# Leading units in another order, kept weight blocks and earlier X transfers in a macaron layer

### What does this kernel compute?

```python
def ffn(x):      # w12: 8192 x 4096, w3: 4096 x 4096
    x12 = einsum('bsk,mk->bsm', x, w12) + b12
    x1, x2 = split(x12, 2, axis=-1)
    return einsum('bsm,nm->bsn', silu(x1) * x2, w3) + b3
def attn(x):     # Wq 4096 x 4096, Wk and Wv 4096 x 1024, 32 heads over 8 kv heads
    q, k, v = rope(x @ Wq), rope(x @ Wk), repeat(x @ Wv)
    scores = einsum('bshd,bstd->bsht', q, k) / sqrt(D)   # over heads of one token
    return einsum('bsht,bstd->bshd', softmax(scores), v) @ Wo
x = x + 0.5 * ffn(layernorm(x))      # x: 4 x 2048 x 4096, float32
x = x + attn(layernorm(x))
x = x + 0.5 * ffn(layernorm(x))
```

### What does the change do?

Leading units run in the order 2, 3, ..., lead-1, 0, 1. Units 0 and 1 use a block loaded under the key "a", which stays in its buffer for units 7 and 5 or 6 of groups 0 and 1. The result of leading unit 0 stays in its buffer ZB1 instead of being read back. VectorE normalises block C ahead of the weight sums of the first unit 5, and the stores of D and C come after leading units 2 and 4 in order of execution instead of after groups lead-5 and lead-3. The gate's last column of C12 is written straight into X's buffer, the other 7,680 columns of which are loaded once the last matmul and the store before are done. Each load of a stored sum `s` waits for its own store and not for the last.

```diff
--- before.py
+++ after.py
@@ -19,6 +19,16 @@
 
 
 LEAD = {"w12A": 9, "w3A": 5, "qkv": 9, "wo": 5, "w12C": 9, "w3C": 5}
+
+KEPT = 2
+
+
+def lead_order(n):
+    return list(range(KEPT, n)) + list(range(KEPT))
+
+
+def lead_key(j):
+    return ("a" if j < KEPT else "e", j)
 
 
 XBLOCK = ((0, (0, 0)), (2, (0, 1)), (3, (1, 1)), (4, (1, 0)))
@@ -81,9 +91,9 @@
         p.stat = p.kind == "res" and p is not projs[-1]
         p.units, p.blocks, p.loads = [], [], []
         p.lead = LEAD[p.name]
-        for j in range(p.lead):
+        for n0, j in enumerate(lead_order(p.lead)):
             u = Unit()
-            u.i, u.j, u.g = 1, j, 0
+            u.i, u.j, u.g, u.n0 = 1, j, 0, n0
             p.units.append(u)
         for j in range(p.J):
             for i in (5, 7, 6, 4) if j < p.lead else (5, 1, 7, 6, 4):
@@ -100,10 +110,10 @@
 
         third = "s1" if p.again else "c"
         trio = (third, "d", "a") if not p.again else (third, "a", "d")
-        for j in range(p.lead):
-            p.loads.append(("e", j))
-            if j in (4, 5):
-                p.loads.append((trio[j - 4], 0))
+        for n0, j in enumerate(lead_order(p.lead)):
+            p.loads.append(lead_key(j))
+            if n0 in (5, 6):
+                p.loads.append((trio[0 if n0 == 5 else trio.index("d")], 0))
         for j in range(p.J):
             p.loads += [(b, j) for b in trio if (b, j) not in p.loads]
         for j in range(p.J):
...
@@ -163,12 +173,14 @@
                 p.U[q] = n["U"]
 
         p.st1, p.st4, p.ld1 = {}, {}, {}
-        for j in range(p.lead):
+        for j in lead_order(p.lead):
             zst[p.at[(1, j)].zb] += 1
             p.st1[j] = zst[p.at[(1, j)].zb]
         p.stlead = zst[ZB6]
         for j in range(p.J):
-            if j < p.lead:
+            if j == 0:
+                pass
+            elif j < p.lead:
                 zld[ZB1] += 1
                 p.ld1[j] = zld[ZB1]
             else:
...
@@ -358,6 +371,10 @@
 
         def gbuf(b, k):
             return fin[:, 512 * (2 * k + b.y):512 * (2 * k + b.y) + 512]
+
+        def gout(b):
+
+            return block4(2)[:, 7680:8192] if b.direct else gbuf(b, 2)
 
         mu, rs = fin[:, 0:1024], fin[:, 1024:2048]
         var = [wl2[1][:, 0:1024].bitcast(F32), wl2[1][:, 1024:2048].bitcast(F32)]
...
@@ -665,8 +682,8 @@
                         g.wait_ge(mm, q.at[(3, i)].mm1)
                 dst, done = raw[p.slot[(b, j)]][:, :], wr[p.slot[(b, j)]]
                 if b in ("s", "s1"):
-                    if j == 0 and not p.again:
-                        g.wait_ge(s2st, 16 * p.ns2)
+                    if not p.again:
+                        g.wait_ge(s2st, 16 * p.s2[j])
                     g.dma_start(out=dst, in_=s2d[p.s2name][j]).then_inc(done, 16)
                 else:
                     g.dma_start(out=dst, in_=wsrc[p.name][j, blkno[b]]).then_inc(done, 16)
@@ -719,10 +736,6 @@
                 for q, p in enumerate(projs):
                     if p.mid:
                         o = projs[q - 1]
-                        sy.wait_ge(mm, o.nmm)
-                        sy.wait_ge(yst[0], 16 * o.yst[0])
-                        sy.wait_ge(yst[1], 16 * o.yst[1])
-                        sy.dma_start(out=block4(2), in_=xn[p.name][0, 1]).then_inc(xl[2], 16)
                     elif not p.ln:
                         o = projs[q - 1]
                         sy.wait_ge(mm, o.nmm)
@@ -755,8 +768,10 @@
                                         "p (k c n) -> p k c n", k=2, c=8)[:, :, b.j]
                                 ).then_inc(rld[b.r], 16)
 
-                        if p.mid and v is not None and v.g == 0 and v.j == 1:
+                        if p.mid and v is not None and v.g == 0 and v.n0 == 1:
+                            c1 = o.by[o.at[(2, o.J - 1)].s][0]
                             sy.wait_ge(dX, p.dxT3r)
+                            sy.wait_ge(yst[c1.y], 16 * c1.yst)
                             sy.dma_start(out=block4(4), in_=xn[p.name][0, 0]
                                          ).then_inc(xl[4], 16)
                         if p.kind == "gate" and s == p.n1 + 5:
@@ -787,24 +802,21 @@
                             sy.wait_ge(aev, v.ev1)
                             sy.dma_start(out=p1d[p.name][v.j], in_=zb[v.zb][:, :]
                                          ).then_inc(zst[v.zb], 16)
-                            if p.ln and v.g == 0 and v.j == p.lead - 5:
+                            if p.ln and v.g == 0 and v.n0 == 2:
 
                                 sy.wait_ge(dX, p.dxD)
                                 sy.dma_start(out=xn[p.name][1, 1], in_=block4(3)
                                              ).then_inc(xst[0], 16)
-                            if p.ln and v.g == 0 and v.j == p.lead - 3:
+                            if p.ln and v.g == 0 and v.n0 == 4:
 
                                 sy.wait_ge(dX, p.dxC)
                                 sy.dma_start(out=xn[p.name][1, 0], in_=block4(4)
                                              ).then_inc(xst[1], 16)
-                        if v is not None and v.i == 5 and v.j < p.lead:
-
-                            if v.j:
-                                sy.wait_ge(zst[ZB1], 16 * p.st4[v.j - 1])
-                            else:
-                                for o in (1, 2):
-                                    w = p.at[(1, p.lead - o)]
-                                    sy.wait_ge(zst[w.zb], 16 * p.st1[w.j])
+                        if v is not None and v.i == 5 and 0 < v.j < p.lead:
+
+                            sy.wait_ge(zst[ZB1], 16 * p.st4[v.j - 1])
+                            if v.j == 1:
+                                sy.wait_ge(zst[ZB6], 16 * p.stlead)
                             sy.dma_start(out=zb[ZB1][:, :], in_=p1d[p.name][v.j]
                                          ).then_inc(zld[ZB1], 16)
                         if u is not None and u.i == 6 and not p.again:
@@ -844,12 +856,20 @@
                                             "p (t c) -> p t c", t=2)
                                     ).then_inc(zst[b.zb], 16)
                         elif p.kind == "gate":
+                            if s == nu + 1:
+                                o = projs[q + 1]
+                                d1 = p.by[p.at[(3, p.J - 2)].s][0]
+                                sy.wait_ge(mm, p.nmm)
+                                sy.wait_ge(yst[d1.y], 16 * d1.yst)
+                                sy.dma_start(out=block4(2)[:, 0:7680],
+                                             in_=xn[o.name][0, 1][:, 0:7680]
+                                             ).then_inc(xl[2], 16)
                             for b in p.by.get(s - 3, []):
                                 sy.wait_ge(dF, b.F)
                                 sy.dma_start(
                                     out=gatedst[p.name][b.h, b.T].rearrange(
                                         "p (k c n) -> p k c n", k=2, c=8)[:, b.j % 2, b.j // 2],
-                                    in_=gbuf(b, 2)
+                                    in_=gout(b)
                                 ).then_inc(yst[b.y], 16)
                         else:
                             for b in p.by.get(s - 2, []):
@@ -943,14 +963,13 @@
                         u = p.units[s]
                         W = wsrc_of(p, u)
                         g0 = s == 0
-                        if u.j == 0:
-
-                            if u.i == 1:
-                                if p.ln:
-                                    t.wait_ge(dX, p.dxA)
-                                else:
-                                    t.wait_ge(xl[0], 16 * p.xl[0])
-                            elif u.i == 5:
+                        if g0:
+                            if p.ln:
+                                t.wait_ge(dX, p.dxA)
+                            else:
+                                t.wait_ge(xl[0], 16 * p.xl[0])
+                        if u.j == 0 and u.g:
+                            if u.i == 5:
                                 t.wait_ge(dX, p.dxT1)
                             elif u.i == 4:
                                 t.wait_ge(dX, p.dxT4)
...
@@ -1274,13 +1297,13 @@
                 if u.i == 6:
                     z1, z5, z7 = zb[ZB1], zb[(ZB5A, ZB5B)[j % 2]], zb[ZB7]
                     v.wait_ge(dZ, u.Z)
-                    if j < p.lead:
+                    if 0 < j < p.lead:
                         v.wait_ge(zld[ZB1], 16 * p.ld1[j])
                     else:
                         v.wait_ge(aev, p.at[(1, j)].ev1)
                     v.tensor_add(z[:, :], z1[:, :], z[:, :]).then_inc(dU, 1)
                     v.wait_ge(dU, p.U[("U2", j)])
-                    if j >= p.lead:
+                    if j == 0 or j >= p.lead:
                         v.wait_ge(zst[ZB1], 16 * p.st1[j])
                     v.tensor_add(z1[:, :], z[:, :], z5[:, :]).then_inc(dU, 1)
```

(25 more changed lines are left out.)

### Where does the old version spend its time?

The page is one execution under the profiler, slowest core; times in us unless marked ns, Lnnn a source line. Parts: engine busy times, 40 slices in busy tenths (PEclk is TensorE's granted clock), DMA queues, the critical chain, the costliest instruction groups (busy, mean ns, idle before and its releaser), DMA issues.

```text
span 3983.5 us, 70855 instructions; the slowest of 8 cores (3925.7 to 3983.5 us)
## 1 busy us (share of the span) xinstructions
PE 3302.3 (83%) x25184; PEld 2390.8 (60%) x25184; DVE 2495.3 (63%) x2987; ACT 1412.9 (35%) x3171; POOL 229.3 (6%) x466
## 2 busy tenths in 40 slices
PE   5899998796897847999865699784899998989987
PEld 1477666674665615776754366561577666766666
DVE  2677666675656646776645476664666556857667
ACT  3144333452333412333323133341244334543333
POOL 0000000000000000000001000000000000000000
PEclk8899999998998968999985799897899999999998
DMA  9888877898998998997995899899766558888789
GB/s 150 184 180 179 164 153 200 221 209 176 202 204 225 256 177 182 198 198 183 227 200 167 206 204 212 225 241 179 181 145 151 121 122 240 203 205 203 190 233 264
DMA packets 227670, 772.83 MB, mean 194 GB/s; under 512 B 20224, under 2 KB 77568, under 8 KB 166912
## 3 DMA queue, kind: packets, MB, share of 16 engines
q0 software_dynamic: 57312, 425.85, 57.1%
q1 hardware_dynamic: 170016, 342.46, 26.5%
HBM read 915.13 MB, written 182.45 MB: 276 GB/s over the span
## 4 chain that ended last, share of the span: by engine, by line
PE 41%; DMA 31%; DVE 16%; issue 7%; ACT 4%; SPq 1%; DVEq 0%; ACTq 0%; POOL 0%; another core or an unknown queue 0%; POOLq 0%
PE bk L887 28%; PE bk L983 11%; DMA x<-xs 4%; DMA raw<-w 4%; DMA xn_w3A<-fin 2%; DMA raw<-wqkv 2%; DVE wsum L1238 2%; DMA xn_w3C<-fin 1%; DMA s_w3A<-raw 1%; ACT fin L1191 1%; DMA xs<-qd 1%; DMA xs<-xin 1%; DVE raw L1247 1%; DMA zb<-u_w3A 1%; DMA qd<-zb 1%
## 5 line engine op out<-in xcount | busy, mean ns | idle before, releaser
L983 PE MATMUL bk<-xs,raw 128*128 128x512 f16 x4352 | 993.1, 388 | 210.0 <-DVE xs L1370 68.0
L887 PE MATMUL bk<-xs,raw 128*128 128x256 f16 x5904 | 761.5, 281 | 191.6 <-DVE wlb L1212 112.1
L983 PEld LDWEIGHTS bk<-xs,raw 128*128 128x128 f16 x4352 | 432.4, 100 | 734.6 <-issue 266.2
L887 PEld LDWEIGHTS bk<-xs,raw 128*128 128x128 f16 x5904 | 588.9, 101 | 291.6 <-issue 207.2
L887 PE MATMUL bk<-xs,wlb 128*128 128x256 f16 x5440 | 664.4, 275 | 87.8 <-ACT e1b L1159 63.4
L887 PE MATMUL bk<-xs,wla 128*128 128x256 f16 x5440 | 667.9, 276 | 66.6 <-ACT e1a L1159 32.8
L887 PEld LDWEIGHTS bk<-xs,wlb 128*128 128x128 f16 x5440 | 532.1, 99 | 177.2 <-issue 107.5
L887 PEld LDWEIGHTS bk<-xs,wla 128*128 128x128 f16 x5440 | 533.0, 99 | 162.0 <-issue 90.6
L887 PE MATMUL bk<-xs,wsum 128*128 128x256 f16 x2256 | 279.2, 274 | 1.9 <-DVE wlb L1212 1.9
L1238 DVE TENSOR_TENSOR wsum<-raw 128x4096 f16<-128x4096 f16 x44 | 100.9, 2292 | 280.4 <-PE bk L887 205.3
L1177 ACT ACTIVATE zb<-bk 128x512 f16<-128x512 f32 x120 | 71.6, 597 | 565.3 <-PE bk L983 412.3
(11 more groups left out here) (134 smaller groups left out, 3560.2 us busy)
## 6 DMA issues: line engine op xcount, KB each, us to landing
raw<-w POOLq DMA_DIRECT2D x196, 1024.0 KB, 10.9
raw<-wqkv POOLq DMA_DIRECT2D x57, 1024.0 KB, 12.7
raw<-s_w12A POOLq DMA_DIRECT2D x48, 1024.0 KB, 7.1
raw<-wo POOLq DMA_DIRECT2D x37, 1024.0 KB, 13.2
raw<-s_w3A POOLq DMA_DIRECT2D x24, 1024.0 KB, 10.0
s_w12A<-raw SPq DMA_DIRECT2D x16, 1024.0 KB, 7.3
x<-fin SPq DMA_DIRECT2D x32, 512.0 KB, 14.8
x<-xs SPq DMA_DIRECT2D x32, 512.0 KB, 13.5
```

The costliest lines, as they stand in the source:

```text
L887: r = t.matmul(ps, wt[:, woff + 128 * c:woff + 128 * c + 128], mv[:, c], start=(first and c == 0), stop=(c == 7), skip_group_check=not first)
L983: r = t.matmul(ps, W[:, o:o + 128], xb[:, kk, c], start=(kk == 0 and c == 0), stop=(kk == 1 and c == 7))
```

### How long did it take before?

| | |
|---|---|
| time, median of 2 runs | 4178.5 us (4142.09 to 4214.91) |
| the profiled execution's own time | 3985.04 us |
| its span, slowest core | 3983.5 us (cores 3925.7 to 3983.5) |
| granted TensorE clock, mean of that core | 0.922 |
| TensorE busy | 3302.3 us (83%) |
| VectorE busy | 2495.3 us (63%) |
| ScalarE busy | 1412.9 us (35%) |
| DMA | 772.83 MB, mean 194 GB/s |
| chain that ended last | PE 41%, DMA 31%, DVE 16%, issue 7%, ACT 4% |

### What happened to the run time?

New time over old: 0.9903, so faster.

The changed kernel takes 3939.6 us (median of 12 runs), the kernel before 3973.7 us (median of 10). The ratio is 0.9903, 95% interval 0.9888 to 0.9918: 0.97% faster, some 38 us of 3974. Every ratio here leaves out the long runs, which go up to 4254 us and in which the cores of one die or both show a lower mean clock (0.81 against 0.93 in the changed kernel's run of 4179.13 us); the two runs of the kernel before that the forecast had, 4214.91 and 4142.09 us, are as long as these.

The account below looks back on a forecast made before the run. It took DMA to be the limit at the starts of the six projections, and subtracted 52 + 10 + 2, about 64 us, from 4178.5 us to reach about 4115 us, range 4045 to 4180.

Parts of the forecast that it names:

- a small gain from kept weight blocks: At the six projection starts, units 0 and 1 keep their blocks, saving two weight loads per projection, 52 us in the sum.
- The time, 4115 us in a range of 4045 to 4180: Whole kernel: from 4178.5 to about 4115 us; faster by over 2% 0.36, within 2% 0.57, slower by over 2% 0.07.
- the forecast 64 us: Whole kernel: the summed gain, 52 us for loads, 10 for the last column and 2 for earlier stores.
- Twelve loads of 5.6 us each, 67 us less 15 for slack: At the six starts: 1.05 MB per load at 188 GB/s, 11 us a projection if DMA-bound, leaving 52 us after slack.
- Earlier stores of D and C, 2 us, which shift the wait from sums to loads: In normalised projections: moves 4.2 MB each earlier, removes none; worth 0 to 10 us, 2 in the sum.
- The way that the forecast named to a slower kernel: Earlier stores delay leading weight loads 22 us in each of three projections, fewer buffers eat the rest: about 4215 us.
- The direct last column, 5 us at each of two starts: At w3A and the other mid projection: X loads before the last store lands, sync queue freed earlier; 10 us in all.

### Why was the prediction wrong, and what the cause is?

**The main cause.** The forecast, a small gain from kept weight blocks, was right in sign, and that was in good part luck. The gain of 0.97% (38 us) comes almost wholly from an edit that the forecast gave no price: the load of a stored weight sum, which waited for all stores of its projection, now waits for its own. That edit alone, on the kernel before, took 3944.3 us, ratio 0.9899 (0.9856 to 0.9942); leaving only the last store out of the old wait took 3938.9 us, ratio 0.9893 (0.9863 to 0.9924). With the old wait put back into the changed kernel the ratio was 0.9981 (0.9943 to 1.0018). The old wait ended when the last store landed, 12 us after its issue, just as the last part of the projection (units 2 and 3 of each group) began. The load queue stood still with it, for 36.31 us in qkv, so that the first stored sum and the weight block behind it went out 31 and 19 us later against the start of the last part than in the changed kernel, and together with two more loads within 2 us. TensorE then waited at the second unit for the sum that had come late, and again before the fifth for small transfers that ran beside the bunched loads. The read-back of a partial result took 18.5 us in qkv, against 6.2 us after the change. From its first unit to its fifth the last part took 198.8 us over the four projections concerned before and 159.3 after, 39.5 us less, of which 35.4 are left at its end. With only the last store left out of the wait it took 158.1, with the old wait put back 194.7. That the bunching made the small transfers slow is read from these times; no run spread the loads with the wait kept.

**The time, 4115 us in a range of 4045 to 4180.** The time measured, 3939.6 us, lies below the range. Two steps failed, the base and the term of the twelve loads. The base from which the gain was taken was 4178.5 us, the median of two runs, though the profiled execution beside them took 3985.04 us, 4.6% less, and the same kernel's median over 10 runs is 3973.7 us. The forecast should have asked why the profiled execution was so much shorter. From 3974 the forecast 64 us would have given 3910, against 3939.6 measured.

**Twelve loads of 5.6 us each, 67 us less 15 for slack.** The largest term of the sum, 52 us, was mis-sized. The new order of the leading units with the kept blocks and the kept result of unit 0, and all else as before, measured a ratio of 0.9973 (0.9936 to 1.0010): 11 us, and perhaps none; and the six starts, where the loads were saved, took 811.8 us together in that kernel, against 813.8 before. The loads did go (27 MB less read from HBM), and the DMA share at the start of qkv fell from 0.92 to 0.87 in the changed kernel. Two of five weight buffers hold kept blocks while the other weights must pass through three, and the traces show one place where this took a gain back. At the start of w3A in the changed kernel one load was issued only after 35.92 us of idle time of its queue, which ended when TensorE was done with a buffer, and VectorE waited for it:

```profile
962.84 0.53 POOL L689 DMA_DIRECT2D raw<-w  x1 [35.92 <-PE bk L907]
...
DVE wsum L1259 <- DMA raw<-w: 10.0, 1, 10.0
```

The 7.9 us won up to the first unit 5 of w3A were given back as 6.3 and 1.8 us in the next two groups. The first of these groups takes 30.0 to 32.2 us in all five traces with kept blocks, and 25.2 and 25.6 us in the kernel before and in the one that only leaves out the last store; but the kernel before with the own wait alone, profiled at a clock of 0.855 to 0.880, took 32.0 us there, so that the kept blocks are the reason is likely and not shown. Why the saved loads gave nothing at the other starts was not settled.

**Earlier stores of D and C, 2 us, which shift the wait from sums to loads.** The shift is there in qkv; the sign of the net is not shown to be right. The wait for weight sums in qkv fell from 12.7 to 3.0 us and the wait for weight loads rose from 30.9 to 35.5. With the stores late again, and block C normalised late again, the first unit 5 of w12A, qkv and w12C, the projections that normalise X, came 7.8, 6.5 and 8.2 us sooner; behind it qkv and w12C lost 5.1 and 10.1 us of that again and w12A only 0.7. In w12A TensorE waited not for loads but for evictions, and these for the small stores of earlier results. The three starts together took 464.8 to 469.9 us in the three traces with early stores and kept blocks, and 463.3 and 466.3 in the two with late ones: no gain of 2 us, rather a small loss. The way that the forecast named to a slower kernel is therefore real, but a third of the 22 us that it allowed per projection, and partly won back. The Trainium skill, page "DMA: Bandwidth & Descriptors", section "Issuing engines are not separate DMA queues", says that transfers started from the sync and the GpSimd engine run on the same 16 DMA engines and interleave; qkv and w12C agree, since the early stores on the one queue made the leading units, which there wait for loads of the other, 6.5 and 8.2 us late.

**The direct last column, 5 us at each of two starts.** The earlier start in w3A came as forecast: the addition that waits for X began 29.7 us after the first matmul of w3A instead of 34.5 us, 4.8 us sooner. But with the column through its buffer again the kernel took 3927.3 us, ratio 0.9871 (0.9845 to 0.9896), no slower than the changed kernel's 0.9903 (0.9888 to 0.9918). Up to the third unit 5 w3A took 121.2 us with the direct column and 120.4 without it; w3C took 102.2 to 108.6 us with it and 111.0 to 111.7 without. The term was over-sized for w3A, where the earlier addition won nothing; for w3C the traces show 2.4 to 9.5 us, but the kernel's time does not.

**What stays open.** The three other parts together are worth some 7.5 us by the ratio of the changed kernel with the old wait put back (0.9981), but its interval (0.9943 to 1.0018) holds none as well, and these runs do not split it. In qkv the last part stayed some 7 us shorter with the old wait put back (208.6 against 215.5 us) and with the kept blocks alone (207.8), mostly behind its fifth unit; why was not settled.

### What carries over to other kernels?

Where one part of a kernel ends and the next begins, look at what stands first in the load queue: a wait for the whole of something ("all stores done") where only one piece is needed also holds back the loads behind it whose buffers are free. Here the bill came some units later under other names: VectorE's sums, an eviction, a read-back on another queue. Price each line of a diff that touches a wait, also the one that looks like tidying; here two of the 65 lines that the diff adds were nearly the whole gain. Traffic saved where the DMA looks full need not be worth its time: twelve loads fewer gave 11 us or nothing here, and keeping blocks pays with the buffers that they sit in. A wait by count on a semaphore that all stores share is safe only while the stores land in order; here the last three in qkv were issued 32 and 36 us apart, and the last landed 12 us after its issue. The Trainium skill, page "DMA: Bandwidth & Descriptors", section "Queues, rings and completion order", says that completion is not first in, first out for one issuing engine; no run here shows stores of one kind overtaking each other.

### What did the runs show of the hardware that was not expected?

One late landing was paid more than once. In qkv the load queue stood idle for 36.31 us up to the landing of the last store, and then four loads of 1 MB went out within 2 us. The first stall of TensorE is only 2.3 us longer than in the changed kernel (5.85 against 3.52). But then two stalls of 4.51 and 6.66 us follow that the changed kernel does not have, and the transfers that ended them are small ones of the other queue, issued beside the four loads: the 256 KB read-back of a partial result took 18.5 us to land, against 6.2 us where the loads went out one by one. The unit behind the third stall started 14.5 us later than in the changed kernel, counted from the start of the last part (median of the cores).

Where the DMA was full, one weight load fewer did not make the stretch shorter. The leading units of qkv, from the first matmul to the first unit 5, before and then after (window, its length, busy us, clock, DMA share, GB/s):

```profile
1427.00:1529.00 102.00, 69.50 (x287) 29.50 (x288) 55.19 (x30) 9.81 (x17) 4.22 (x8) 0.80 1.00 185
```

```profile
1406.00:1515.00 109.00, 73.19 (x289) 30.41 (x290) 60.74 (x34) 9.93 (x17) 3.70 (x7) 0.78 0.95 185
```

Both move 185 GB/s, and the kernel with one weight load fewer in that stretch (seven issues against eight) took 7 us longer. The two stores of X, 2 MB each, now go out at 1437.32 and 1462.50, early in it, where they went out at 1473.19 and 1517.21 before, the second near its end. With these stores put back late the stretch took 101.9 us, with seven loads, against 101.3 us in the kernel before, with eight (medians of the cores): without the stores' effect the load saved was worth nothing here.
